# Two attention stages of a four-layer model: three score buffers and block turns on VectorE in the first, an interleaved start in the last

## What was changed

In the first attention the scores get three buffers in turn, the sums half as much room, and the front and the tail share one bank. VectorE turns the sums and the divided sums itself, in blocks of 32 by 32, so ScalarE's copy of them and TensorE's turning matmuls go; the order of the rows of W_o is changed to suit. The mask is applied as the rows are added. ScalarE instead of VectorE spreads the queries over the heads (four copies in place of one product). The batches are unrolled, and GpSimd's copies of the context go. In the last attention the first four tiles (two batches) are normalised, turned and projected ahead of the others, whose work runs between; its batches are unrolled too, GpSimd's copies go, and VectorE instead of GpSimd multiplies the last unit of all by the inverse.

```diff
-    LAG = 2
-    after = ["W0", "F1", "W1", "F2", "T0 W2", "F3 T1", "T2 G0 W3", "T3 G5"]
+    PAIRS = U // 2
+    RING = 3
     W = P // G
+    QB = S // W
...
-        scores = [ph.psum(f"scores{i}", [P, G, S]) for i in range(2)]
-        out_sums = ph.psum("out_sums", [P, G, S])
...
+        out_blocks = ph.sbuf("out_blocks", [P, 2, 2, QB, W])
+        inverse = ph.sbuf("inverse", [P, 2, 2, QB])
+        mixed = ph.sbuf("mixed", [P, 2, QB, G, DH])
+        mixedT = ph.sbuf("mixedT", [P, 2, S])
+        scores = [ph.psum(f"scores{i}", [P, G, S]) for i in range(RING)]
+        out_sums = ph.psum("out_sums", [P, 2, S])
+        side = ph.psum("side", [P, 512])
...
+        def tile(b, u):
+            return scores[(U * b + u) % RING]
...
+            def turn_rows(b):
+                pe.wait_ge(normed, QT * (b + 1))
+                if b >= 3:
+                    pe.wait_ge(tail_added, QT * (b - 2))
+                elif b:
+                    pe.wait_ge(front_copied, 3 * b)
+                for q in range(QT):
+                    last = pe.transpose(side[:, P * q:P * (q + 1)], xn[:, q, :], sh.ident[:, :])
+                last.then_inc(front_filled, 1)
+            def keys_values(b):
+                pe.wait_ge(front_copied, 3 * b + 1)
+                pe.matmul(side[:, 0:S], wT[:, 1, :], sh.ctxT[:, S * b:S * (b + 1)], start=True, stop=True)
+                for t in range(QT):
+                    last = pe.matmul(side[:, S + D * t:S + D * (t + 1)], sh.ctxT[:, S * b + P * t:S * b + P * (t + 1)], wT[:, 2, :],
+                                     start=True, stop=True)
+                last.then_inc(front_filled, 1)
+            def queries(b):
+                pe.wait_ge(front_copied, 3 * b + 2)
+                pe.matmul(side[:, 0:S], wT[:, 0, :], xnT[:, :], start=True, stop=True).then_inc(front_filled, 1)
+            def score_pair(b, p):
+                n = U * b + 2 * p
+                if p == 0:
 
                     pe.wait_ge(front_copied, 3 * (b + 1))
+                if b == 0 and p == 1:
+                    pe.wait_ge(tw.scaled, 1)
+                if n + 2 > RING:
+                    pe.wait_ge(exp_done, n + 2 - RING)
+                half, t = p // 2, p % 2
                 for pair in range(2):
                     for j in range(2):
                         rows = slice(R * (2 * pair + j), R * (2 * pair + j + 1))
+                        last = pe.matmul(tile(b, 2 * p + pair)[:, 2 * j:2 * j + 2, :], kT[rows, b % 2, P * t:P * (t + 1)],
+                                         q_head[rows, b % 2, 2 * half:2 * half + 2, :], start=True, stop=True)
                     last.then_inc(scored, 1)
+            def value_products(b, u):
+                half, t, pair = u // 4, u // 2 % 2, u % 2
+                g = 2 * half + pair
+                pe.wait_ge(clipped, U * b + u + 1)
+                if u % 4 == 0 and 2 * b + half:
+                    pe.wait_ge(out_turned, 2 * b + half)
+                for j in range(G):
+                    last = pe.matmul(out_sums[W * j:W * (j + 1), pair, :], v_one[:, b % 2, t, G * g + j, :],
+                                     probs[:, u % 4, j, :], start=(t == 0 and pair == 0), stop=(t == QT - 1), skip_group_check=True)
+                last.then_inc(summed, 1)
+            def out_product(b):
+                pe.wait_ge(mixed_turned, b + 1)
+                if b < NB - 2:
+                    pe.wait_ge(front_copied, 3 * (b + 3))
+                elif b == NB - 2:
+                    pe.wait_ge(tw.copied, 2)
                 else:
+                    pe.wait_ge(tail_added, QT * b)
+                for q in range(QT):
+                    last = pe.matmul(side[:, D * q:D * (q + 1)], mixedT[:, b % 2, P * q:P * (q + 1)], wT[:, 3, :],
+                                     start=True, stop=True)
+                last.then_inc(tail_filled, 1)
...
+            turn_rows(0)
+            pe.wait_ge(w_loaded, 64)
+            keys_values(0)
+            ternary_totals()
+            queries(0)
+            for b in range(NB):
+                for p in range(PAIRS):
+                    score_pair(b, p)
+                    for u in (2 * p - 2, 2 * p - 1):
+                        if u >= 0:
+                            value_products(b, u)
+                        elif b:
+                            value_products(b - 1, U + u)
+                    if p == 0 and b + 1 < NB:
+                        turn_rows(b + 1)
+                    if p == 1 and b + 1 < NB:
+                        keys_values(b + 1)
+                    if p == 2 and b + 1 < NB:
+                        queries(b + 1)
+                    if p < 2 and b == NB - 1:
+                        turn_ternary(p)
+                    if p == 3 and b:
+                        out_product(b - 1)
+            value_products(NB - 1, U - 2)
+            value_products(NB - 1, U - 1)
+            out_product(NB - 1)
...
+            def copy_queries(b):
+                act.wait_ge(front_filled, 3 * b + 3)
+                if b == 0:
+                    act.wait_ge(tiles_set, 1)
+                if b >= 2:
+                    act.wait_ge(scored, U * (b - 1))
+                for i in range(G):
+                    last = act.activation(q_head[:, b % 2, i, :], side[:, 0:S], ACT.Copy, scale=in_tile[:, i:i + 1])
+                last.then_inc(front_copied, 1)
+            def exponents(b, u):
+                act.wait_ge(scored, U * b + u + 1)
+                if U * b + u >= 4:
+                    act.wait_ge(summed, U * b + u - 3)
+                act.activation(probs[:, u % 4, :, :], tile(b, u)[:, :, :], ACT.Exp).then_inc(exp_done, 1)
...
+            copy_rows(0)
+            copy_keys_values(0)
+            copy_queries(0)
+            for b in range(NB):
+                for p in range(PAIRS):
+                    exponents(b, 2 * p)
+                    exponents(b, 2 * p + 1)
+                    if p == 0 and b + 1 < NB:
+                        copy_rows(b + 1)
+                    if p == 1 and b + 1 < NB:
+                        copy_keys_values(b + 1)
+                    if p == 2 and b + 1 < NB:
+                        copy_queries(b + 1)
...
+            def turn_sums(b, half):
+                dve.wait_ge(summed, U * b + 4 * (half + 1))
+                dve.transpose(out_blocks[:, half, :, :, :].rearrange("p g c r -> p (g c r)"),
+                              out_sums[:, :, :].rearrange("p g q -> p (g q)")).then_inc(out_turned, 1)
+            def divide(b, half):
+                dve.wait_ge(out_turned, 2 * b + half + 1)
+                dve.reciprocal(inverse[:, half, :, :], out_blocks[:, half, :, :, DH]).then_inc(inverted, 1)
+                dve.wait_ge(inverted, 2 * b + half + 1)
+                dve.tensor_tensor(mixed[:, b % 2, :, 2 * half:2 * half + 2, :].rearrange("p c g d -> p g c d"),
+                                  out_blocks[:, half, :, :, 0:DH],
+                                  inverse[:, half, :, :].unsqueeze(3).to_broadcast([P, 2, QB, DH]), ALU.mult).then_inc(mixed_ready, 1)
+            def turn_mixed(b):
+                dve.wait_ge(mixed_ready, 2 * (b + 1))
+                if b >= 2:
+                    dve.wait_ge(tail_filled, b - 1)
+                dve.transpose(mixedT[:, b % 2, :], mixed[:, b % 2, :, :, :].rearrange("p c g d -> p (c g d)")).then_inc(mixed_turned, 1)
+            def add_rows(b):
+                dve.wait_ge(tail_filled, b + 1)
+                for q in range(QT):
+                    n = b * QT + q
+                    dve.scalar_tensor_tensor(sh.x_all[:, n, :], side[:, D * q:D * (q + 1)], sh.query_mask[:, n:n + 1],
+                                             sh.x_all[:, n, :], ALU.mult, ALU.add).then_inc(tail_added, 1)
...
+            ternary_scales()
+            find_moments(1)
+            normalise(1)
+            for b in range(NB):
+                for p in range(PAIRS):
+                    clip(b, 2 * p)
+                    if p == 0 and b:
+                        turn_sums(b - 1, 1)
+                    if p == 2:
+                        turn_sums(b, 0)
+                    clip(b, 2 * p + 1)
+                    if p == 0 and b:
+                        divide(b - 1, 1)
+                        turn_mixed(b - 1)
+                    if p == 2:
+                        divide(b, 0)
+                    if p == 1 and b + 2 < NB:
+                        find_moments(b + 2)
+                    if p == 3 and b:
+                        add_rows(b - 1)
+                    if p == 3 and b + 2 < NB:
+                        normalise(b + 2)
+                    if p < 3 and b == 0:
+                        ternary_rounds(p)
+            turn_sums(NB - 1, 1)
+            divide(NB - 1, 1)
+            turn_mixed(NB - 1)
+            add_rows(NB - 1)
...
@@ last attention @@
-            for step in (2, 0, 1):
-                front(0, 0, True, step)
-            front(1, 1, False, 2)
-            one(0, 0, True, True)
```

(204 more changed lines are left out.)

158 lines of the change are left out of this document (43 added, 115 removed).

## The computation

```python
def _layernorm(x, axis=-1, eps=1e-05):
    m = jnp.mean(x, axis=axis, keepdims=True)
    v = jnp.var(x, axis=axis, keepdims=True)
    return (x - m) / jnp.sqrt(v + eps)

def masked_softmax(scores, mask):
    scores = jnp.clip(scores, -50.0, 50.0)
    exp_scores = jnp.exp(scores)
    if mask is not None:
        exp_scores = jnp.where(mask, exp_scores, 0.0)
    denom = jnp.sum(exp_scores, axis=-1, keepdims=True)
    denom = jnp.where(denom <= 0.0, 1.0, denom)
    return exp_scores / denom

# layer 0: 16 heads of 8; q from the normalised x, k and v from ctx
scores = jnp.einsum('bhqd,bhkd->bhqk', q, k) / np.sqrt(D_HEAD)
attn = masked_softmax(scores, mask[:, None, :, None])
out = jnp.einsum('bhqk,bhkd->bhqd', attn, v)
x = x + out.transpose(0, 2, 1, 3).reshape(B, -1, 128) @ W_o.T
...
# layer 3: 8 heads of 16; the softmax runs over the heads (axis 1)
scores = jnp.einsum('bhqd,bhkd->bhqk', q, k) / jnp.sqrt(jnp.float32(dh))
attn = jax.nn.softmax(scores, axis=1)
ctx = jnp.einsum('bhqk,bhkd->bhqd', attn, v)
x = x + jnp.einsum('bsd,ed->bse', ctx.transpose(0, 2, 1, 3).reshape(b, s, d), W_O)
```

## Baseline

| What | Before |
|---|---|
| device time, median of 3 runs | 1173.54 us (1170.56 to 1173.73) |
| profiled execution, and its span | 1179.47 us, 1177.6 us |
| TensorE, VectorE, ScalarE, GpSimd busy over the span | 77%, 63%, 50%, 44% |
| first attention, batches (32.3 to 154.0 us): TensorE, VectorE, ScalarE busy | 99.92, 78.19, 77.88 us of 121.7 us, TensorE's granted clock 0.97 |
| its turning matmuls of the sums and of the divided sums | 10.5 us (64 of them) and 3.7 us (16 of them) |
| last attention, 936.0 to 1062.0 us: TensorE, VectorE, GpSimd busy | 104.30, 105.21, 111.00 us of 126 us |
| last attention: first statistics, first scores | at 911.39 us and 931.19 us |

### Its profile

One profiled execution on the slowest core, in us unless ns is written; L12 is line 12 of the kernel. 1 busy time (PEld: TensorE's weight loads), 2 busy tenths in 40 slices (PEclk: granted clock), 3 DMA queues, 4 the chain that ended last, 5 costly groups with the idle time before them and its releaser, 6 DMA issues. The chain is left out here.

```text
span 1177.6 us, 24577 instructions
## 1 busy us (share of the span) xinstructions
PE 906.2 (77%) x8536; PEld 599.8 (51%) x8537; DVE 743.7 (63%) x2437; ACT 584.4 (50%) x1429; POOL 522.0 (44%) x434
## 2 busy tenths in 40 slices
PE   2788824358899896979799999986095588885997
PEld 2333312236666664746466666655095345554564
DVE  1566668548787864764588788847113488884343
ACT  1566616428787772422777777640074343431110
POOL 2011014856666651020355555532665289894111
PEclk8899965559999997989999999985598599997999
DMA  4000000040000002091000000000112000001000
GB/s 109 1 1 1 1 10 1 1 147 2 2 2 0 1 1 63 1 217 37 19 17 15 11 11 11 2 2 1 60 58 64 9 1 1 0 2 52 10 10 18
DMA packets 41325, 28.67 MB, mean 24 GB/s; under 512 B 11265, under 2 KB 36882, under 8 KB 41218
## 3 DMA queue, kind: packets, MB, share of 16 engines
q1 hardware_dynamic: 39970, 24.70, 7.9%
q0 software_dynamic: 1248, 2.59, 0.7%
HBM read 22.09 MB, written 5.19 MB: 23 GB/s over the span
## 5 line engine op out<-in xcount | busy, mean ns | idle before, releaser
L2914 POOL TENSOR_TENSOR l2a_probs<-l2a_probs,l2a_inverse 128x1024 f32<-128x1024 f32 x64 | 121.2, 1894 | 101.5 <-DVE l2a_inverse L3049 101.5
L3024 ACT ACTIVATE l2a_probs<-l2a_masked,l2a_minus_max 128x256 f32<-128x256 f32 x256 | 126.9, 497 | 37.5 <-DVE l2a_minus_max L3071 37.0
L2403 POOL TENSOR_TENSOR l1a_probs<-l1a_probs,l1a_minus_max 128x512 f32<-128x512 f32 x96 | 97.6, 1040 | 58.1 <-DVE l1a_minus_max L2692 58.1
L2692 DVE CUSTOM_DVE_ANT_0 l1a_probs<-l1a_scores,l1a_mask 128x256 f32<-128x256 f32 x256 | 91.8, 420 | 14.0 <-PE l1a_scores L2478 9.8
L2971 PE MATMUL l2a_scores_even<-l2a_kT,l2a_qT 64*128 64x256 f32 x256 | 72.6, 403 | 8.8 <-DVE l2a_minus_max L3071 7.7
L568 ACT ACTIVATE l0a_probs<-l0a_scores 128x1024 f32<-128x1024 f32 x64 | 62.3, 1021 | 32.5 <-PE l0a_scores L479 32.5
L3057 DVE STREAM_TRANSPOSE l2a_probsT<-l2a_probs 128x1024 f32<-128x1024 f32 x64 | 77.8, 1216 | 0.9 <-POOL l2a_probs L2914 0.9
L1632 POOL TENSOR_TENSOR l3a_probs<-l3a_probs,l3a_inverse 128x1024 f32<-128x1024 f32 x32 | 75.5, 2359 | 0.1
L2971 PE MATMUL l2a_scores_odd<-l2a_kT,l2a_qT 64*128 64x256 f32 x256 | 72.6, 404 | 0.0
L2953 PE MATMUL l2a_out_sums<-l2a_probsT,l2a_values 32*64 32x256 f32 x2048 | 68.7, 406 | 5.0 <-DVE l2a_probsT L3057 5.0
L3071 DVE CUSTOM_DVE_ANT_0 l2a_masked<-l2a_scores_odd,l2a_mask 128x256 f32<-128x256 f32 x128 | 48.7, 417 | 35.0 <-PE l2a_scores_odd L2971 24.8
(11 more groups left out here) (365 smaller groups left out, 2237.9 us busy)
## 6 DMA issues: line engine op xcount, KB each, us to landing
route_w<-in_L_ffn_w SPq DMA_DIRECT2D x1, 2048.0 KB, 15.2
route_w<-in_L_ffn_w SPq DMA_DIRECT2D x4, 512.0 KB, 9.5
l2a_mask<-in_mask_BxSxS_ff SPq DMA_DIRECT2D x8, 256.0 KB, 2.7
route_slots_in<-route_zeros SPq DMA_DIRECT2D x1, 1472.0 KB, 9.4
expertw_w_gate<-in_L_ffn_w SPq DMA_DIRECT2D x1, 1408.0 KB, 6.3
expertw_w_up<-in_L_ffn_w SPq DMA_DIRECT2D x1, 1408.0 KB, 9.5
l2r_rows<-route_slots_in SPq DMA_DIRECT2D x5, 264.0 KB, 3.9
expertw_w_down<-in_L_ffn_w SPq DMA_DIRECT2D x2, 512.0 KB, 10.7
```

Source lines behind the costliest of these rows:

```text
L2403: pool.tensor_tensor(rows, rows, minus_max[:, r % 2, 2 * s:2 * s + 2].unsqueeze(2).to_broadcast([P, 2, S]), ALU.subtract).then_inc(lowered, 1)
L2692: last = dve.tensor_tensor_reduce(out=probs[:, r % 2, j, i, :], in0=scores[:, j, i, :], in1=mask[:, par, q, :], scale=-1.0, scalar=LARGEST ...
L2914: pool.tensor_tensor(buf, buf, inverse[:, u % 4, :].unsqueeze(2).to_broadcast([P, G, S]), ALU.mult).then_inc(scaled, 1)
L3024: last = act.activation(probs[:, u % 4, j, :], masked[:, u % 2, j, :], ACT.Exp, scale=-1.0, bias=minus_max[:, u % 2, j:j + 1], accum_out=s ...
```

## A guess before measuring

TensorE was to pace the first attention at 12.2 us per batch, with GpSimd nearly full in the last. Gains of 21, 3, 1 and 6 us sum to 31 us, 27 us kept: 1146 us, between 1135 and 1162 us.

## Measured

Change in run time: -2.8%.

The changed kernel takes 1140.49 us (median of 4 runs, 1138.5 to 1142.51) against 1173.63 us for the kernel before: a ratio of 0.972, with a 95% interval of 0.9696 to 0.9744. The profiled execution took 1141.98 us, with a span of 1140.0 us.

What follows compares the result with a forecast made beforehand.

Steps and rivals of the forecast that it cites:

- A batch of 12.2 us paced by TensorE: First attention's loop: 11.6 us of TensorE work plus about half a microsecond of waits, 2.7 us less per batch.
- Its reason: First attention: a third buffer lets the next score pair start during the last exponent; turning matmuls between score pairs go.
- 21 us over eight batches: First attention's loop: the gain of 2.7 us per batch, taken over all eight batches.
- VectorE's turns at 1.5 us a batch: First attention: two turns of 512 elements and one of 256 per batch cost VectorE 1.5 us.
- the rival in which slow turns hold up TensorE (1181 us): First attention: turns of the sums take 3 us each, loop batch 17 us, kernel about 1181 us; chance of slower 0.04.
- The last tail, 3 us: Behind the first attention's last batch: the tail loses its copy and two turning rounds, some 3 us.
- The earlier start of the first attention, 1 us: Begin of the first attention: its earlier start gives 1 us.
- The last attention, 6 us: Last attention: GpSimd's copies, the last multiplication and the interleaved start together gain 6 us.
- The start, put at 3 us: Last attention: the interleaved start brings the first scores some 3 us forward.
- GpSimd's copies were put at 2.4 us: Last attention, where GpSimd is nearly full: its copies, 2.4 us in this stretch, go.
- The last multiplication: End of the last attention: it takes 1.2 us on VectorE in place of 2.36 us on GpSimd.
- The 4 us kept back for late steps in a tight order: Whole kernel: 27 of 31 us kept, since TensorE and VectorE run in one tight order and late steps delay the next.

## Looking back

### Why the prediction was right, and where its terms were off

The main cause of the fall from 1173.63 to 1140.49 us is that TensorE, the pace-setter of the first attention, lost idle time and work in every batch: 14.88 us a batch became 11.72 us, with TensorE busy for 12.70 us before and 11.19 us after. The runs split the 3.16 us in two nearly equal parts.

- **In-order waits in the tail, 1.65 us a batch.** TensorE turned half of the sums, waited 0.7 us for VectorE to divide them before it could turn the other half into the same bank, turned the divided sums, and waited 0.8 us for VectorE's copy of them before the projection. With the steps of the old tail only moved apart, no matmul removed and still two score buffers, a batch took 13.23 us and the kernel 1163.84 us instead of 1175.12 us. The change gives both turns to VectorE, so that TensorE's only step of the tail comes after other work; in a batch of the changed kernel TensorE waits only once, 0.4 us for normalised rows. That this is worth the same 1.65 us there is read from the trace and from the sum of the two parts; it was not undone by itself.
- **The third buffer and the turning matmuls, 1.5 us a batch together.** With two buffers back in the changed kernel a batch took 12.87 us; with ten turning matmuls back, 12.28 us; with both, 13.26 us, and the kernel 1152.54 us instead of 1140.49 us. The two overlap a little, because matmuls that are only work fill time in which TensorE would wait for exponents: with two buffers its idle time in a batch fell from 1.64 to 1.05 us when they came in.

The prediction, 1146 us between 1135 and 1162 us, held. By the traces the change is worth 37 us, 31 us by the forecast's sum, of which it kept 27 us; the medians, 33 us apart, lie nearer to it than the traces do. Point by point:

- **A batch of 12.2 us paced by TensorE: right in mechanism, 0.5 us too long.** The sum of TensorE's products was put at 11.6 us; they measure 11.19 us. Half a microsecond was allowed for the wait for the normalised rows; it is 0.4 us, and total idle time 0.53 us.
- **Its reason was half the reason.** It gave the gain to the third buffer and to matmuls that "stand between the score pairs". The waits inside the tail, the largest single part, were in the trace before; the forecast did not name them, and its sum of products with half a microsecond of waits took them as gone without a reason.
- **21 us over eight batches: mis-sized.** It is 27.2 us. The seven batches after the first gave 22.2 us, where 2.7 us each would be 18.9. The first batch alone fell from 18.56 to 13.59 us; TensorE's idle time in it fell from 5.2 to 1.4 us (kernel before, then changed kernel; stretch, length, TensorE's busy time first):

```profile
32.29:50.85 18.56, 13.38 (x104) 5.68 (x108) 11.96 (x28) 10.38 (x14) 1.44 (x2) 0.83 0.00 1
```

```profile
32.14:45.73 13.59, 12.22 (x94) 4.88 (x98) 9.12 (x22) 10.04 (x15) 0.80 (x1) 0.76 0.00 1
```

  With two buffers and the ten matmuls put back it still took 15.0 us, and with the old tail spread it stayed at 18.56 us. So most of that step comes from other rearrangements of the first batch (among them the rounding of the next stage's weights in three portions, their turns moved to the last batch, and the second batch normalised ahead). Which of them was not isolated.
- **VectorE's turns at 1.5 us a batch: too cheap, and harmless.** Two turns of 711 ns and one of 445 ns are 1.9 us. VectorE is busy for 9.55 of 11.72 us, and the rival in which slow turns hold up TensorE (1181 us) did not come about: in the whole batch TensorE waits for VectorE only 0.4 us, for the normalised rows. The Trainium skill (VectorE: DVE Perf Modes, "The three transpose paths") says that VectorE turns 32 by 32 blocks only, where TensorE turns 128 by 128 in full. The trace has the turns at these times and does not show the size of a block; the change's reordered rows of the output weights are what makes blocks enough.
- **The last tail, 3 us: measured 3.5 us.** From the last value product to the next stage's first statistic it took 7.08 us and now takes 3.61 us.
- **The earlier start of the first attention, 1 us: measured 0.15 us.** The first exponent began at 32.14 instead of 32.29 us. GpSimd now finds the first inverse root ahead of a long fill, but VectorE's normalisation then runs into that fill (below): the first two normalisations take 1.87 us together instead of 0.60 us. The product for the queries still begins 0.49 us sooner (27.14 instead of 27.63 us). Then ScalarE's four copies of the queries take 1.57 us where VectorE's one product took 1.22 us (kernel before, then changed kernel):

```profile
28.89 1.22 DVE L605 TENSOR_TENSOR l0a_q_head<-l0a_front_bank,l0a_in_tile 128x1024 f32<-128x1024 f32 x1 [5.32 <-PE l0a_front_bank L439]
```

```profile
28.40 1.57 ACT L521 ACTIVATE l0a_q_head<-l0a_side,l0a_in_tile 128x256 f32<-128x256 f32 x4 [1.31 <-PE l0a_side L402]
```

  What the start would be without the fill was not tried.
- **The last attention, 6 us: measured 6.5 us.** With the last attention's change alone in the kernel before, its stage took 152.5 us, against 159.3 us before and 152.8 us in the changed kernel. The terms differ from the forecast's. The start, put at 3 us, gave 4.1: first scores come 4.5 us sooner after the stage's begin (15.35 instead of 19.88 us), and first exponents 5.5 us, but the second batch begins 18.27 instead of 16.87 us after the first and gives 1.4 us back. GpSimd's copies were put at 2.4 us, and the six batches after that take only 1.2 us less. The last multiplication came as forecast: the stretch from the last batch's first exponent on takes 1.2 us less, with 1.23 us on VectorE in place of 2.36 us on GpSimd.
- **The 4 us kept back for late steps in a tight order** were not lost: batches repeat at 11.72 us without drift.

### What to carry to other kernels

When an engine with an in-order queue is nearly full, sum its busy time and its waits over one period of the loop, and price the waits one by one: here 1.5 us of 14.88 us were waits for another engine between two adjacent steps of one chain, and moving the steps apart took them away with no other change. Work removed from the queue is worth less than its length as long as waits remain that it was filling: here 0.97 us of matmuls lengthened the batch by 0.56 us. Read the first batch and the stretch behind the last one apart from the loop: they carried 5 us that the loop's period does not show, 1.8 us in the first batch and 3.5 us behind the last.

### What the hardware showed beyond expectation

**A fill on GpSimd held up VectorE.** The timeline and the line's spread of durations (min/median/max, ns) in the changed kernel:

```profile
21.08 1.82 POOL L370 MEMSET l0a_v_one<- 128x2048 f32 x1
21.17 1.87 DVE L276 TENSOR_SCALAR l0a_xn<-x_all,l0a_moments 128x128 f32<-128x128 f32 x2 [0.76 <-POOL l0a_moments L288]
```

```profile
L276 DVE TENSOR_SCALAR l0a_xn<-x_all,l0a_moments x16: 338/342/1803, 21.2 to 105.1; 128x128 f32<-128x128 f32 x16
```

One normalisation took 1803 ns instead of 342 ns, from just after the fill's start to about its end. In the kernel before an addition to two numbers of each row took 1319 ns instead of 169 ns beside the same fill, while two aggregations of statistics, 0.25 us, went through beside it unslowed:

```profile
19.92 1.80 POOL L409 MEMSET l0a_v_one<- 128x2048 f32 x1 [16.35 <-POOLq L161]
20.14 0.25 DVE L267 BATCH_NORM_AGGREGATE l0a_moments<-l0a_stats 128x2 f32<-128x6 f32 x2
...
20.43 1.32 DVE L269 TENSOR_SCALAR l0a_moments<-l0a_moments 128x2 f32<-128x2 f32 x1
```

The Trainium skill (SBUF — State Buffer, "SBUF: two separate sides") says that VectorE and GpSimd share a pair of ports, and that whichever of a GpSimd operation and one of certain VectorE operations starts first holds it for its whole length while the other is blocked; these rows agree with it, the fill having started first in both kernels.

**TensorE's clock helped the earlier start of the last attention, and then fell.** From the first scores to the first exponents the granted clock (the column after GpSimd's busy time) was 0.50 in the kernel before and 1.00 in the changed kernel, and the stretch took 3.69 us instead of 4.64 us:

```profile
931.19:935.83 4.64, 4.64 (x10) 2.17 (x12) 2.45 (x2) 0.01 (x1) 0.00 (x0) 0.50 0.00 0
```

```profile
895.54:899.23 3.69, 3.25 (x13) 1.28 (x12) 2.48 (x3) 0.60 (x1) 0.00 (x0) 1.00 0.00 0
```

Then TensorE stood idle for 3.4 us up to 902.16 us, and for 2.4 us up to 911.61 us. The stretches around it in the changed kernel:

```profile
899.00:901.00 2.00, 0.00 (x0) 0.00 (x0) 1.97 (x3) 1.77 (x5) 0.54 (x1) 1.00 0.00 0
901.00:903.00 2.00, 0.84 (x4) 0.84 (x5) 0.59 (x1) 2.00 (x6) 0.72 (x1) 0.79 0.00 0
903.00:905.00 2.00, 2.00 (x10) 1.79 (x9) 0.00 (x0) 0.53 (x2) 1.27 (x1) 0.50 0.03 8
...
911.00:913.00 2.00, 1.39 (x10) 1.20 (x10) 1.18 (x2) 0.82 (x2) 2.00 (x2) 0.85 0.00 0
913.00:915.00 2.00, 2.00 (x8) 0.50 (x12) 0.94 (x2) 0.33 (x1) 2.00 (x3) 0.50 0.00 0
```

The clock fell to its lower level (1.2 GHz) twice, and a unit's score products took 2.08 us at 912.86 us instead of 1.13 us. In the kernel before it fell once in that batch, and one unit's score products took 2.08 us there too:

```profile
939.00:941.00 2.00, 2.00 (x14) 1.78 (x15) 0.67 (x2) 1.42 (x3) 0.29 (x1) 0.71 0.00 0
941.00:943.00 2.00, 2.00 (x5) 0.50 (x4) 0.94 (x2) 0.00 (x0) 2.00 (x2) 0.50 0.01 4
```

The mean clock of that batch is 0.81, against 0.88 in the kernel before. How much of the 1.4 us by which the batch is longer the clock accounts for was not isolated.
